# Float32r matmul kernel: other distances between stationary and moving tiles, modulo 128 bytes

## The chip, the cores and the metric

The kernel runs on one core of one Trainium2 chip. The metric is the device time of one execution in microseconds.

## The reference

The input x has shape (4, 512, 256, 4): 4 batches of 512 tokens, 256 channels, 4 slices. The computation, cut to what matters:

```python
h = einsum('bhid,oi,od->bho', x, weighted_sum, weight)            # token mixing
# attention block on xa = layernorm(h)
xn  = rmsnorm(xa, scale1)
q, k, v = split(xn @ qkv_w.T)                                     # 16 heads of 16
q, k = exp(-0.5*q*q), exp(-0.5*k*k)
kv  = einsum('bhnd,bhne->bhde', k, v)
z   = 1 / (einsum('bhnd,bhd->bhn', q, k.sum(2)) + 1e-6)
xa  = xa + gamma * (einsum('bhnd,bhde,bhn->bhne', q, kv, z) @ proj_w.T + proj_b)
mlp = gelu(rmsnorm(xa, scale2) @ conv1_w.T + conv1_b) @ conv2_w.T + conv2_b
h   = h + xa + gamma * mlp
# FFN in the frequency domain on layernorm(h)
h   = h + real(ifft(fft(layernorm(h)) @ w_complex)) + bias
```

## The kernel before, in words

Every large product is a split product. Each operand is held as two float32r tiles, a high part (a rounded copy, written by ScalarE) and a low part (the rest, by VectorE), and `split_mm` (lines 288 to 292) issues three matmuls into the same PSUM bank: high by high (L290), the low stationary tile by high (L292), high by the low moving tile (L291). Each matmul has a load of its stationary tile of 128 x 128 ahead of it; the moving tile has 256 or 512 columns.

```python
nc.tensor.matmul(bank_ap, w_hi, m_hi_, start=first, stop=False)
nc.tensor.matmul(bank_ap, w_lo, m_hi_, start=False, stop=False)
return nc.tensor.matmul(bank_ap, w_hi, m_lo_, start=False, stop=last)
```

The profile names tiles by what is written and read, and prints `ps<-moving,stationary`. A tile name without its number can stand for several tiles (`c_hi` is c1_hi or c2_hi).

The stages, with stationary and moving tile:

- Token mixing: the x halves (xhi_ring, xlo_ring) are stationary, the combined weights wtok_hi/wtok_lo move, 256 columns. The first batch (`first_tok_mix`, L310 to L321) follows its transfers depth by depth; the other three (`tok_mix`) run tile by tile, 24 matmuls a tile.
- Between tiles 2 and 3 of a batch's mixing the normalized tiles xn of the batch before are turned with 8 transposes (`turn`, L348) against `ident`, and split into xn_hi/xn_lo.
- k and v of a token tile: xn_hi/xn_lo stationary, qkv_hi/qkv_lo moving with 512 columns (L429 to L433). q: the same with 256 columns.
- kv (L455) and its product with proj (L494) are plain float32 and go through the array in two passes. Their turned result is split into g_hi/g_lo.
- Attention: the turned q, in the space of wtok_hi/wtok_lo, is stationary, g moves with 256 columns.
- conv1: c1_hi/c1_lo stationary, xn_hi/xn_lo moving with 512 columns. ScalarE writes gelu to x_ring's space, its halves go to the space of xhi_ring/xlo_ring.
- conv2: those halves stationary, c2_hi/c2_lo moving, 256 columns. FFN: xn_hi/xn_lo stationary, the 256 x 256 matrix m_hi/m_lo moving, 256 columns. m is made from the frequency weights by small float32 matmuls.

Each engine works through a list written out by hand, and counters (semaphores) tie the lists together: `xt` waits for ScalarE's `xn_ready`, conv1 waits for VectorE's `xn2lo_ready`, and so on. Mixing of batches 1 to 3 comes first, with the transposes of the batches before between its tiles; then qkv of batches 0 to 3, with the attention of earlier batches between its tiles; then conv1, conv2, turning and FFN of all batches, interleaved.

The tiles in SBUF are reserved by `sb(name, shape)` in the order of the code, and come to stand one behind the other. Two unused tiles of 16 float32 values (64 bytes) a partition stand among them, ahead of wtok_hi and of qkv_hi:

```python
wtok = sb("wtok", [P, D, CH * C])
sb("half_line_w", [P, HALF_LINE])
wtok_hi = sb("wtok_hi", [P, D, CH * C], F32R)
```

The sizes a partition, in the order of the code: x_ring, xhi_ring, xlo_ring, wtok, wtok_hi, wtok_lo 16384 bytes each; k 8192; v 8256; h, u 16384; xn 4096; xn_hi, xn_lo 16384; m_sb 2048; qk 4096; qkv_hi, qkv_lo 6144; proj 2048; c1 and c2 halves 4096 each; m_hi, m_lo 2048; vecs 32; gain 16; ident, warm 512; table_in 4; headmask 512; kv_masked, kvt 1024; neg_b 2048; row_sum, row_mean 16; ksum 8; g_hi, g_lo 2048. Slices of these tiles that a matmul of a split product takes start at whole multiples of 128 bytes from the tile's start.

Of the kernel before, what the change touches and what calls it, by code (L numbers as in the profile page):

```python
# [36 lines left out]
P = 128  # L37
# [35 lines left out]
LEAD_X_REST = LEAD_X_SECOND + T  # L73
LAST_PAIR = (B - 1, PAIRS - 1)
LAST_FFN_BANKS = (6, 6, 7, 2)
HALF_LINE = 16
WARM_UP = 9


def build(nc, lead, x, vec, chan, qkv_w, proj_w, conv1_w, conv2_w, out):  # L80
    with ExitStack() as ctx:
        def sb(name, shape, dt=F32):
            return ctx.enter_context(nc.sbuf_tensor(name, shape, dt))
# [10 lines left out]
        glo = xlo_ring[:, :, :].rearrange("p a n -> p (a n)").rearrange("p (r j n) -> p r j n", r=2, j=HT)  # L94

        wtok = sb("wtok", [P, D, CH * C])
        sb("half_line_w", [P, HALF_LINE])
        wtok_hi = sb("wtok_hi", [P, D, CH * C], F32R)
        wtok_lo = sb("wtok_lo", [P, D, CH * C], F32R)
        stage = wtok[:, :, :].rearrange("p a n -> p (a n)")  # L100
# [17 lines left out]
        u = sb("u", [P, B, TT, C])  # L118
        xn = sb("xn", [P, TT, C])
        xn2 = (xn[:, :, :], x_ring[:, 3, :].rearrange("p (t n) -> p t n", t=TT))  # L120
        xn_hi = sb("xn_hi", [P, B, CH, T], F32R)
        xn_lo = sb("xn_lo", [P, B, CH, T], F32R)
        lead_w = u[:, B - 1, :, :].rearrange("p t n -> p (t n)")[:, 0:CH * C + C]
# [2 lines left out]
        m_sb = sb("m_sb", [P, T])  # L126
        m_full = m_sb[:].rearrange("p (m n) -> p m n", m=CH)
        qk = sb("qk", [P, TT, C])
        sb("half_line_qkv", [P, HALF_LINE])
        qkv_hi = sb("qkv_hi", [P, CH, 3 * C], F32R)  # L130
        qkv_lo = sb("qkv_lo", [P, CH, 3 * C], F32R)
        proj = sb("proj", [P, CH, C])
# [1 line left out]
        c1_lo = sb("c1_lo", [P, CH, HID], F32R)  # L134
        c2_hi = sb("c2_hi", [P, HT, C], F32R)
        c2_lo = sb("c2_lo", [P, HT, C], F32R)
        m_hi = sb("m_hi", [P, CH, C], F32R)
        m_lo = sb("m_lo", [P, CH, C], F32R)
        vecs = sb("vecs", [P, V_END])
# [10 lines left out]
        row_sum = sb("row_sum", [P, 2, CH])  # L150
        row_mean = sb("row_mean", [P, 2, CH])
        ksum = sb("ksum", [P, CH])
        g_hi = sb("g_hi", [P, CH, C], F32R)
        g_lo = sb("g_lo", [P, CH, C], F32R)
        den = sb("den", [P, TT * CH * HPH])
# [1315 lines left out]
```

## Time and profile before

| | us |
|---|---|
| median of 3 runs | 188.83 (187.82 to 189.67) |
| profiled execution | 188.69 |
| its span, first to last instruction | 187.0 |
| TensorE matmuls busy | 181.5 (97%) |
| VectorE busy | 141.4 (76%) |
| ScalarE busy | 114.0 (61%) |
| GpSimd busy | 32.8 (18%) |

The span is what the trace covers; the profiled execution's own time is 1.7 us longer. Matmuls are pipelined and their ends are modelled, so their busy time says when TensorE had work, and the distance between starts says how fast it went through it. TensorE's mean granted clock is 1.000 of full.

### The profile page before, as it was taken

What the parts mean: (1) busy time and instruction counts of PE and PEld (TensorE: products, weight loads), DVE (VectorE), ACT (ScalarE), POOL (GpSimd) and SP (SyncE); (2) the same over time, 40 slices, a digit from 0 to 9 for tenths busy, and PEclk for the clock granted to TensorE, in tenths of its full rate; (3) what the DMA queues carried; (4) which work ended last, traced back from release to release, by engine and by line L of the source; (5) the groups of instructions that cost most, each with busy time, mean ns of one, the idle gap of its engine ahead of it and who ended that gap; (6) DMA issues with size and microseconds to landing.
All of it is one profiled execution on the core that took longest, in us unless ns stands there. A gap on an engine that the chain in (4) does not pass through costs nothing.

```text
span 187.0 us, 3490 instructions
## 1 busy us (share of the span) xinstructions
PE 181.5 (97%) x1346; PEld 171.1 (92%) x1346; DVE 141.4 (76%) x278; ACT 114.0 (61%) x224; POOL 32.8 (18%) x36
## 2 busy tenths in 40 slices
PE   7799999999999999999999999999999999999994
PEld 7699998999999898989988999888998999999993
DVE  0479765969698555983981996999884995898994
ACT  4096649967472895672387378999796633622220
POOL 3344050140611200000002000201130200020571
DMA  5986869737200000000000000000000001101106
GB/s 186 342 307 230 307 225 390 257 123 245 96 0 4 0 0 0 4 0 0 0 4 0 0 0 4 4 0 0 4 0 0 4 0 56 56 4 51 61 5 224
DMA packets 5200, 14.91 MB, mean 80 GB/s; under 512 B 704, under 2 KB 960, under 8 KB 5184
## 3 DMA queue, kind: packets, MB, share of 16 engines
q1 hardware_dynamic: 5184, 14.69, 22.1%
q8 instruction: 11, 0.18, 0.4%
q14 instruction: 5, 0.04, 0.1%
HBM read 12.59 MB, written 2.10 MB: 79 GB/s over the span
## 4 chain that ended last, share of the span: by engine, by line
PE 81%; DMA 6%; DVE 5%; ACT 2%; POOL 1%; SPq 1%; issue 1%
PE ps L290 18%; PE ps L291 18%; PE ps L292 18%; PE ps L348 7%; PE ps L433 4%; PE ps L429 4%; PE ps L431 4%; DMA x_ring<-lead 4%; PE ps L455 4%; DMA x_ring<-x 2%; DVE xlo_ring L1055 2%; PE ps L494 2%; POOL r L966 1%; SPq L250 1%; PE ps L405 1%; ACT xhi_ring L659 1%
## 5 line engine op out<-in xcount | busy, mean ns | idle before, releaser
L659 ACT ACTIVATE xhi_ring<-x_ring 128x512 fp32r<-128x512 f32 (+1 forms) x36 | 27.2, 770 | 6.0 <-DMA x_ring<-lead 3.6
L290 PE MATMUL ps<-wtok_hi,xhi_ring 128*128 128x256 f32 x96 | 26.9, 281 | 0.0
L292 PE MATMUL ps<-wtok_lo,xhi_ring 128*128 128x256 f32 x96 | 26.7, 278 | 0.0
L291 PE MATMUL ps<-wtok_hi,xlo_ring 128*128 128x256 f32 x96 | 26.7, 278 | 0.0
L659 ACT ACTIVATE xn_hi<-ps 128x512 fp32r<-128x512 f32 x24 | 13.1, 594 | 11.7 <-PE ps L348 11.7
L796 ACT ACTIVATE x_ring<-ps,vecs 128x512 f32<-128x512 f32 x16 | 11.0, 685 | 14.2 <-PE ps L292 14.0
L290 PEld LDWEIGHTS ps<-wtok_hi,xhi_ring 128*128 128x128 f32 x96 | 18.0, 188 | 0.0
L292 PEld LDWEIGHTS ps<-wtok_lo,xhi_ring 128*128 128x128 f32 x96 | 18.0, 188 | 0.0
L291 PEld LDWEIGHTS ps<-wtok_hi,xlo_ring 128*128 128x128 f32 x96 | 18.0, 188 | 0.0
L290 PE MATMUL ps<-c_hi,xhi_ring 128*128 128x256 f32 x64 | 18.0, 281 | 0.0
L291 PE MATMUL ps<-c_hi,xlo_ring 128*128 128x256 f32 x64 | 17.8, 278 | 0.0
L292 PE MATMUL ps<-c_lo,xhi_ring 128*128 128x256 f32 x64 | 17.7, 277 | 0.0
L971 POOL TENSOR_TENSOR r<-ss,minus_half 128x4 f32<-128x4 f32 x4 | 4.8, 1194 | 72.4 <-ACT xn L774 50.7
L1060 DVE TENSOR_TENSOR xlo_ring<-x_ring,xhi_ring 128x1024 fp32r<-128x1024 f32 x12 | 14.5, 1221 | 3.3 <-ACT xhi_ring L659 3.2
L1245 DVE TENSOR_TENSOR xlo_ring<-x_ring,xhi_ring 128x512 fp32r<-128x512 f32 x16 | 11.0, 688 | 7.2 <-ACT xhi_ring L659 7.1
L966 POOL TENSOR_TENSOR r<-st,minus_half 128x8 f32<-128x8 f32 x4 | 9.3, 2322 | 34.7 <-DVE st L1107 34.7
L728 ACT ACTIVATE k<-ps 128x256 f32<-128x256 f32 x16 | 6.1, 378 | 14.0 <-PE ps L433 13.8
L290 PE MATMUL ps<-xn_hi,c_hi 128*128 128x512 f32 x32 | 13.3, 417 | 0.2 <-DVE xn_lo L1239 0.2
L429 PE MATMUL ps<-qkv_hi,xn_hi 128*128 128x512 f32 x32 | 13.1, 408 | 0.0
L697 ACT ACTIVATE xn<-h,nm,r 128x256 f32<-128x256 f32 x16 | 8.3, 591 | 7.4 <-DVE nm L1112 7.4
L291 PE MATMUL ps<-xn_hi,c_lo 128*128 128x512 f32 x32 | 12.6, 394 | 0.0
L292 PE MATMUL ps<-xn_lo,c_hi 128*128 128x512 f32 x32 | 12.6, 394 | 0.0
(144 smaller groups left out, 543.9 us busy)
## 6 DMA issues: line engine op xcount, KB each, us to landing
x_ring<-x SPq DMA_DIRECT2D x12, 512.0 KB, 4.2
out<-h SPq DMA_DIRECT2D x7, 256.0 KB, 2.0
x_ring<-lead SPq DMA_DIRECT2D x3, 512.0 KB, 7.5
wtok<-conv_w SPq DMA_DIRECT2D x2, 512.0 KB, 4.4
wtok<-qkv_w SPq DMA_DIRECT2D x1, 768.0 KB, 5.4
x_ring<-lead SPq DMA_DIRECT2D x2, 256.0 KB, 4.5
k<-lead SPq DMA_DIRECT2D x1, 512.0 KB, 5.4
x_ring<-chan SPq DMA_DIRECT2D x1, 512.0 KB, 3.7
```

The source lines that it names most:

```text
L290: nc.tensor.matmul(bank_ap, w_hi, m_hi_, start=first, stop=False)
L291: nc.tensor.matmul(bank_ap, w_lo, m_hi_, start=False, stop=False)
L292: return nc.tensor.matmul(bank_ap, w_hi, m_lo_, start=False, stop=last)
L348: mm = nc.tensor.transpose(ps[:, bank, (c * PAIR + t) * P:(c * PAIR + t + 1) * P], tiles[:, PAIR * p + t, c * P:(c + 1) * P], ident[:])
L429: nc.tensor.matmul(ps[:, bank, :], xn_hi[:, b, c, rows], qkv_hi[:, c, C:3 * C], start=(c == 0), stop=False)
L431: nc.tensor.matmul(ps[:, bank, :], xn_hi[:, b, c, rows], qkv_lo[:, c, C:3 * C], start=False, stop=False)
L659: nc.scalar.activation(dst, src, ACT.Copy).then_inc(done, 1)
L697: nc.scalar.activation(xn[:, t, :], h[:, b, t, :], ACT.Identity, bias=nm1[:, b, 0, t:t + 1], scale=r1[:, b, 0, t:t + 1]).then_inc(xn_ready, 1)
L796: nc.scalar.activation(g[:, j, :], ps[:, CONV1_BANKS[(HT * b + j) % 2], :], ACT.Gelu, bias=vecs[:, V_CONV1B + j:V_CONV1B + j + 1]).then_in ...
L966: nc.gpsimd.tensor_tensor(r1[:, b].rearrange("p n t -> p (n t)"), st1[:].rearrange("p n t -> p (n t)"), minus_half[:], ALU.pow).then_inc(r ...
L1060: nc.vector.tensor_tensor(xlo_ring[:, d, :], x_ring[:, d, :], xhi_ring[:, d, :].bitcast(F32), ALU.subtract).then_inc(xlo_ready, 1)
L1245: nc.vector.tensor_tensor(glo[:, b % 2, j, :], g[:, j, :], ghi[:, b % 2, j, :].bitcast(F32), ALU.subtract).then_inc(gelo_ready, 1)
```

## The change

The two unused tiles of 64 bytes are replaced by five: 96 bytes ahead of wtok_hi, 96 ahead of xn_hi, 32 ahead of qkv_hi, 64 ahead of m_hi, 96 ahead of g_hi. Nothing else is changed: the same instructions stand in the same order on every engine.

```diff
--- before.py
+++ after.py
@@ -73,7 +73,7 @@
 LEAD_X_REST = LEAD_X_SECOND + T
 LAST_PAIR = (B - 1, PAIRS - 1)
 LAST_FFN_BANKS = (6, 6, 7, 2)
-HALF_LINE = 16
+QUARTER = 8
 WARM_UP = 9
 
 
@@ -94,7 +94,7 @@
         glo = xlo_ring[:, :, :].rearrange("p a n -> p (a n)").rearrange("p (r j n) -> p r j n", r=2, j=HT)
 
         wtok = sb("wtok", [P, D, CH * C])
-        sb("half_line_w", [P, HALF_LINE])
+        sb("gap_w", [P, 3 * QUARTER])
         wtok_hi = sb("wtok_hi", [P, D, CH * C], F32R)
         wtok_lo = sb("wtok_lo", [P, D, CH * C], F32R)
         stage = wtok[:, :, :].rearrange("p a n -> p (a n)")
@@ -118,6 +118,7 @@
         u = sb("u", [P, B, TT, C])
         xn = sb("xn", [P, TT, C])
         xn2 = (xn[:, :, :], x_ring[:, 3, :].rearrange("p (t n) -> p t n", t=TT))
+        sb("gap_xn", [P, 3 * QUARTER])
         xn_hi = sb("xn_hi", [P, B, CH, T], F32R)
         xn_lo = sb("xn_lo", [P, B, CH, T], F32R)
         lead_w = u[:, B - 1, :, :].rearrange("p t n -> p (t n)")[:, 0:CH * C + C]
@@ -126,7 +127,7 @@
         m_sb = sb("m_sb", [P, T])
         m_full = m_sb[:].rearrange("p (m n) -> p m n", m=CH)
         qk = sb("qk", [P, TT, C])
-        sb("half_line_qkv", [P, HALF_LINE])
+        sb("gap_qkv", [P, QUARTER])
         qkv_hi = sb("qkv_hi", [P, CH, 3 * C], F32R)
         qkv_lo = sb("qkv_lo", [P, CH, 3 * C], F32R)
         proj = sb("proj", [P, CH, C])
@@ -134,6 +135,7 @@
         c1_lo = sb("c1_lo", [P, CH, HID], F32R)
         c2_hi = sb("c2_hi", [P, HT, C], F32R)
         c2_lo = sb("c2_lo", [P, HT, C], F32R)
+        sb("gap_ffn", [P, 2 * QUARTER])
         m_hi = sb("m_hi", [P, CH, C], F32R)
         m_lo = sb("m_lo", [P, CH, C], F32R)
         vecs = sb("vecs", [P, V_END])
@@ -150,6 +152,7 @@
         row_sum = sb("row_sum", [P, 2, CH])
         row_mean = sb("row_mean", [P, 2, CH])
         ksum = sb("ksum", [P, CH])
+        sb("gap_g", [P, 3 * QUARTER])
         g_hi = sb("g_hi", [P, CH, C], F32R)
         g_lo = sb("g_lo", [P, CH, C], F32R)
         den = sb("den", [P, TT * CH * HPH])
```

## Rows read from the trace of the kernel before

**Rows 1.** The page: busy time of each engine, and the chain's shares.

```profile
PE 181.5 (97%) x1346; PEld 171.1 (92%) x1346; DVE 141.4 (76%) x278; ACT 114.0 (61%) x224; POOL 32.8 (18%) x36
...
PE 81%; DMA 6%; DVE 5%; ACT 2%; POOL 1%; SPq 1%; issue 1%
```

**Rows 2.** TensorE's waits: us in total, times, longest us.

```profile
PE ps L348 <- ACT xn L697: 0.3, 1, 0.3
PE ps L290 <- DVE xn_lo L1239: 0.2, 1, 0.2
```

**Rows 3.** Busy us (and count) by engine in one stretch, then clock, DMA.

```profile
30.40:184.00 153.60, 153.34 (x1123) 143.86 (x1124) 121.82 (x245) 96.97 (x198) 22.81 (x19) 1.00 0.11 38
```

**Rows 4.** The chain in order of time: start us, us, what.

```profile
16.91 4.28 DMA x_ring<-x
...
25.48 2.57 POOL r L966
...
29.77 0.59 ACT xn L697
...
30.41 0.66 PE ps L348 x4
...
42.38 0.87 PE ps L348 x8
```

**Rows 5.** Timeline, block starts on slow level: start us, us, engine, what.

```profile
33.74 0.28 PE L290 MATMUL ps<-wtok_hi,xhi_ring 128*128 128x256 f32 x1
...
42.22 0.27 PE L348 MATMUL ps<-ident,xn 128*128 128x128 f32 x1
...
181.30 0.28 PE L290 MATMUL ps<-m_hi,xn_hi 128*128 128x256 f32 x1
...
182.72 0.28 PE L290 MATMUL ps<-m_hi,xn_hi 128*128 128x256 f32 x1
```

**Rows 6.** Timeline, block starts on fast level.

```profile
45.81 0.28 PE L290 MATMUL ps<-wtok_hi,xhi_ring 128*128 128x256 f32 x1
...
53.98 0.38 PE L348 MATMUL ps<-ident,xn 128*128 128x128 f32 x2
...
171.16 0.28 PE L290 MATMUL ps<-c_hi,xhi_ring 128*128 128x256 f32 x1
...
173.89 0.27 PE L348 MATMUL ps<-ident,h 128*128 128x128 f32 x1
```

**Rows 7.** Timeline, 512-column blocks of qkv and conv1.

```profile
60.93 0.39 PE L429 MATMUL ps<-qkv_hi,xn_hi 128*128 128x512 f32 x1
...
65.05 0.27 PE L348 MATMUL ps<-ident,xn 128*128 128x128 f32 x1
...
162.92 0.40 PE L290 MATMUL ps<-xn_hi,c_hi 128*128 128x512 f32 x1
...
164.31 0.28 PE L290 MATMUL ps<-c_hi,xhi_ring 128*128 128x256 f32 x1
```

**Rows 8.** Matmul groups by line and shape: xcount, busy us, mean ns.

```profile
L290 PE MATMUL ps<-wtok_hi,xhi_ring 128*128 128x256 f32 x96 | 26.9, 281 | 0.0
...
L290 PE MATMUL ps<-c_hi,xhi_ring 128*128 128x256 f32 x64 | 18.0, 281 | 0.0
...
L290 PE MATMUL ps<-xn_hi,c_hi 128*128 128x512 f32 x32 | 13.3, 417 | 0.2 <-DVE xn_lo L1239 0.2
L429 PE MATMUL ps<-qkv_hi,xn_hi 128*128 128x512 f32 x32 | 13.1, 408 | 0.0
...
L290 PE MATMUL ps<-g_hi,wtok_hi 128*128 128x256 f32 x32 | 9.2, 287 | 0.0
```

**Rows 9.** VectorE subtractions by line and shape.

```profile
L1245 DVE TENSOR_TENSOR xlo_ring<-x_ring,xhi_ring 128x512 fp32r<-128x512 f32 x16 | 11.0, 688 | 7.2 <-ACT xhi_ring L659 7.1
...
L1049 DVE TENSOR_TENSOR wtok_lo<-wtok,wtok_hi 128x512 fp32r<-128x512 f32 x3 | 2.1, 686 | 0.0
```

**Rows 10.** Timeline, the last matmul.

```profile
184.01 0.28 PE L292 MATMUL ps<-m_lo,xn_hi 128*128 128x256 f32 x1
```

## Prediction

> **What bounds the kernel now.** I read the page first for who is busy: TensorE is busy for 181.5 us of the 187.0 us span and makes up 81% of the chain that ended last [rows 1]. That alone would leave room for waits, so I read TensorE's list of waits next: after its start, TensorE's matmuls wait for other engines only twice, 0.3 us before the first batch's turned tiles (ACT xn) and 0.2 us in the middle of conv1 of batch 1 (DVE xn_lo) [rows 2]. The table of stretches says the same: from 30.40 to 184.00 us matmuls cover 153.34 of 153.60 us, at full granted clock [rows 3]. The chain read in order of time shows the one stretch where TensorE is not the bound: up to 30.41 us it runs through a transfer of x, VectorE, GpSimd's power and ScalarE's normalization, and only then into TensorE [rows 4]. So the time is 30.4 us that data sets, 153.6 us that the issue of matmuls sets, and a tail of 3 us after the last matmul starts at 184.01 [rows 10].
>
> A busy TensorE doesn't say how fast it goes: a 256-column matmul is drawn 278 to 287 ns long [rows 8] and its neighbours overlap it. So I take the distance from one start to the next, over whole blocks. In the timeline the token mixing of batch 2, tiles 0 to 2 (3 tiles of 24 matmuls) goes from 33.74 to 42.22 us: 8.48 us / 72 = 117.8 ns each. The same three tiles of batch 3, same lines, same shapes, same offset of 64 bytes, go from 45.81 to 53.98: 8.17 / 72 = 113.5 ns. No wait lies in either. The slow level is also that of the last FFN tile pair, 12 matmuls from 181.30 to 182.72 (118 ns) [rows 5], the fast one that of conv2 of batch 3, 24 matmuls from 171.16 to 173.89 (114 ns) [rows 6]. Reading the starts of all blocks behind 30.4 us I count 360 of the 256-column matmuls near 118 ns and 336 near 113.5; a block keeps its level until another kind of work comes between. These four blocks are the ends of each list.
>
> The 512-column ones have no such clean levels: 18 of qkv from 60.93 to 65.05 are 229 ns each, 6 of conv1 from 162.92 to 164.31 are 232 ns [rows 7].
>
> **The change part by part.** It adds no instruction, no wait and no transfer; it moves start addresses. With tiles placed one behind the other and each start on a multiple of 32 bytes (my reading of how the names come out), the arithmetic on the sizes is: before, x_ring and its halves, h, u, xn and xn_hi/lo at 0 modulo 128; wtok_hi/lo, k, v, qkv, proj, c1, c2, m at 64; ident and g at 0. After, wtok_hi/lo, k and v at 96; h, u and xn at 32; xn_hi/lo at 0; qkv, proj, c1, c2 at 32; m at 96; ident at 32; g at 0. So each three-matmul split product goes from 64 apart to 96 (mixing, FFN, conv1) or 32 (qkv, conv2, attention), which is what the title says.
>
> How many feel it: 96 x 3 matmuls of mixing (216 of them behind 30.4 us), 64 x 3 of conv2, 32 x 3 each of q, attention and FFN: 216 + 192 + 288 = 696 of 256 columns; and 32 x 3 each of conv1 and of k/v, 192 of 512 columns [rows 8].
>
> The price of a step of 32 bytes is not in the trace, since all split products there are 64 apart. I bound it from both sides.
> - From below by streams of full rate: eight transposes of 128 float32 columns with their own loads take 0.87 us, 109 ns each [rows 4]. If no 256-column matmul took longer than that, and no 512-column one longer than twice that (218), the gain would be 360 x 8.8 + 336 x 4.5 = 4.7 us and 192 x 12.5 = 2.4 us, together 7.1 us.
> - The two levels give the nearest rows. All 696 on the fast one: 360 x 4.3 ns = 1.55 us less. All on the slow one: 336 x 4.3 = 1.45 us more.
> - From above I take the same distance again beyond the slow level, since one level more of the same size is the next thing that such a lock could give: 696 x 4.3 = 3.0 us on top, 4.4 us in all, and 192 x 5 ns = 1.0 us for the 512-column ones, 5.4 us together.
>
> The value I take is the first of the level rows, 1.5 us less. The reason is the two levels themselves: the same work with the same addresses has two stable speeds, so what decides is how the load of the next stationary tile and the stream of the moving tile stand to one another in time. At half a period apart (64 of 128), ahead and behind are the same thing, so a pair can lock on either side. A quarter apart breaks this symmetry. If it leaves one level, the one with fewer stalls is the one that holds, because a stalled stream slips until it stalls less. This is an inference; nothing before shows it.
>
> Other things that move, each costed at nothing. The mixing ahead of 29.43 us: 156 split matmuls, already at the fast level; being faster is worth nothing, since the second pair of transposes starts at 30.41 when ScalarE's xn is there [rows 4]; being slower by 4.3 ns each (0.67 us) would be hidden up to the 0.3 us that TensorE waits there [rows 2], and cost some 0.35 us. VectorE: a subtraction of 512 columns from two tiles 64 apart (wtok, wtok_hi) takes 686 ns and from two tiles 0 apart (x_ring, xhi_ring) 688 ns [rows 9], so its operands' distance costs nothing; xn, h and u at 32 against x_ring at 0 should not either. Transposes change from 0 apart to 32 for q and the ring's normalized tiles; there are 136 behind 30.4 and they run at 109 ns, so 4 ns on 48 of them is 0.2 us. k against v changes nothing, both move together.
>
> Where does a gain go? Behind 30.4 us TensorE is next to itself almost everywhere. The one thin place is 140.88 us, where conv1 of batch 1 already waits for xn_lo [rows 2]; what is saved between 113 and 140 us, about a sixth of the stretch, may turn into a longer wait there. I leave this at a loss of 0.1 to 0.2 us of the gain.
>
> Sum: profiled execution 188.69 us (187.0 span and 1.7 around it) - 1.55 + 0.15 = 187.3 us. The median of the runs, 188.83, is 0.1 above the profiled one, so I say **187.3 us**.
>
> The Trainium skill bears against all this. Its page TensorE: Matmul & The Clock Gate, in the steps of issuing a matmul, says that TensorE has two independent SBUF read ports and that loading the next weights takes no read bandwidth from the running matmul; and SBUF — State Buffer puts its lines at 16 bytes, of which 32, 64 and 96 are all whole multiples. By these rules the offset is irrelevant and the time stays at 188.8. The trace does not quite agree: two speeds, 113.5 and 117.8 ns, for the same instructions on the same tiles.
>
> **The rivals.**
> - *The excess largely goes.* The stall is a clash of the two read streams and 64 bytes is not its best distance. Then both levels fall towards the 109 ns of the transposes. Half of the 7.1 us bound: 3.5 us, 185.3 us. For it: no known work explains why 512 columns cost 229 to 232 ns and not 218 [rows 7]. Against it: the fast level is only 4.5 ns above the bound, so there may be no clash left in it.
> - *Slower.* The asymmetric distance leaves the slow level alone, or one beyond it. The place is the steady run of split products behind 30.4 us, the price 4.3 ns for each of the 336 that are fast now (1.45 us), and 5 ns for each of the 192 of 512 columns (1.0 us): 188.8 + 2.5 = 191.3 us. It decides once more than 8 in 10 of the matmuls end on the slow level and the 512-column ones rise with them. For it: conv2 is on the fast level in all but its last two tiles at 64, so there is something to lose there. Against: nothing ties 64 to the fast level, as mixing shows.
> - *Nothing but a new draw.* The bytes do not matter; which level a block gets is set by the instant at which it starts, and changes from run to run by itself: 188.8 us, within 0.8 either way. The three times before differ by 1.85 us, more than half of what separates all-fast from all-slow (3.0 us), which fits blocks that draw their level. This also stands for the case that the placement is not what I worked out. It is the rule of the skill's pages, stated above.
>
> **How the numbers follow.** My forecast (one level, the fast one) 0.36, at 187.3; excess goes 0.27, at 185.3; new draw 0.19, at 188.8; slower 0.18, at 191.3. What this kernel's measurement can tell from no change is about 1%, 1.9 us. My forecast lies 0.8% below, so somewhat over a quarter of its chance falls over 1% faster (0.10); the second gives nearly all of its own (0.26); the draw is within but for 0.02; of the slower case five sixths lie over 1% (0.15). Faster 0.36, within 0.47, slower 0.17. The range must reach to both outer cases: 183.8 (two thirds of the 7.1 us) to 191.3. The forecast's own range is 186.3 to 188.3.
>
> **What the changed profile would show.** Right: the same two windows of mixing both near 113.5 ns, q and attention as well, TensorE's total down by about 1.5 us and waits as they are. If the first rival holds, starts come 109 to 112 ns apart and the 512-column ones under 225. If the slower one, mixing at 118 or more throughout. If only the draw, blocks at 113.5 and at 118 in other places. The prediction is wrong if levels other than these appear with their size depending on the stage, for then the sign of the distance (96 or 32) matters, which I treated as equal; or if the gain of a stage is eaten by a wait that I do not list.

## The result, and the profile after

The changed kernel is slower. Its median is 191.16 us over 4 runs (190.73 to 191.49), that of the kernel before in the same rounds 189.19 us over 4 runs (187.82 to 189.67). The ratio is 1.0121 with a 95% interval of 1.0087 to 1.0154: 1.2% more, or 1.97 us, where I had forecast 187.3 us. The time lies outside the forecast's own range of 186.3 to 188.3 us, and near the slow end of the wide range of 183.8 to 191.3 us that was to cover the rivals as well.

One correction to what stands ahead of the prediction: wtok, wtok_hi and wtok_lo take 8192 bytes a partition each, not 16384. The places modulo 128 and 256 are unaffected. No trace prints an address, so the placement is worked out from the sizes; what supports it is scan16 below, where slices moved by 32 bytes inside a tile show the cycle of spacings of the changed kernel.

The page of the changed kernel has the same instructions, and more of the chain is TensorE's (compare [rows 1]). First its busy times with their share of the span and count, then the chain's shares by engine:

```profile
PE 184.4 (97%) x1346; PEld 173.9 (92%) x1346; DVE 142.0 (75%) x278; ACT 114.5 (61%) x224; POOL 32.9 (17%) x36
...
PE 93%; DMA 3%; DVE 1%; SPq 1%; ACT 0%; issue 0%
```

TensorE's waits of after (us in total, times, longest):

```profile
PE ps L565 <- POOL minus_half L939: 1.1, 1, 1.1
PE ps L396 <- DMA k<-lead: 0.7, 1, 0.7
PE ps L293 <- DVE xn_lo L1242: 0.2, 1, 0.2
```

The first two are at the start and have their like before. The 0.3 us that TensorE waited for the first normalized tiles [rows 2] is gone. The wait in conv1 is still 0.2 us. No new wait has come. The table of stretches, from the second pair of transposes to the last matmul (us of the stretch, busy us and count for PE, PEld, DVE, ACT, POOL, then clock, DMA share, GB/s):

```profile
30.62:186.10 155.48, 155.31 (x1126) 145.52 (x1124) 122.00 (x245) 96.14 (x197) 22.87 (x19) 1.00 0.10 35
```

It was 153.60 us before [rows 3] and is 155.48 now, covered by matmuls as tightly and at the same granted clock of 1.00. So 1.9 us of the loss are matmuls that follow one another more slowly. The profiled executions differ by 2.18 us (190.87 against 188.69): 1.88 here, 0.21 in the start of the stretch (30.62 against 30.41), and 0.1 behind it.

Now the block starts, in the timeline (start us, us, engine, what). The two windows of token mixing, three tiles of 24 matmuls each, that ran at 117.8 and at 113.5 ns before [rows 5, 6]:

```profile
33.94 0.28 PE L293 MATMUL ps<-wtok_hi,xhi_ring 128*128 128x256 f32 x1
...
42.58 0.27 PE L351 MATMUL ps<-ident,xn 128*128 128x128 f32 x1
...
46.34 0.28 PE L293 MATMUL ps<-wtok_hi,xhi_ring 128*128 128x256 f32 x1
...
54.97 0.38 PE L351 MATMUL ps<-ident,xn 128*128 128x128 f32 x2
```

8.64 us / 72 = 120.0 ns and 8.63 / 72 = 119.9 ns. This answers two questions at once: there is one level now, as I had argued, and it lies beyond both old ones, 2.2 ns over the slow level and 6.5 over the fast. Within a nanosecond, each block of mixing goes through one cycle of six spacings, 118 121 117 125 116 123 (sum 720), from behind its first matmuls to its last (the starts in the trace are whole nanoseconds; the lines shown here are rounded to 10). The blocks of conv2 and of the FFN that answer to those of [rows 5, 6]:

```profile
173.04 0.29 PE L293 MATMUL ps<-c_hi,xhi_ring 128*128 128x256 f32 x1
...
175.88 0.38 PE L351 MATMUL ps<-ident,h 128*128 128x128 f32 x2
...
183.33 0.29 PE L293 MATMUL ps<-m_hi,xn_hi 128*128 128x256 f32 x1
...
184.77 0.29 PE L293 MATMUL ps<-m_hi,xn_hi 128*128 128x256 f32 x1
```

conv2, now 32 apart, takes 2.84 / 24 = 118.3 ns where it took 113.8; the FFN, 96 apart, 1.44 / 12 = 120.0 ns where it took 118.3. And the 512-column blocks [rows 7], 18 matmuls of k/v at 32 and 6 of conv1 at 96 (modulo 128):

```profile
61.91 0.39 PE L432 MATMUL ps<-qkv_hi,xn_hi 128*128 128x512 f32 x1
...
66.11 0.38 PE L351 MATMUL ps<-ident,xn 128*128 128x128 f32 x2
...
164.57 0.39 PE L293 MATMUL ps<-xn_hi,c_hi 128*128 128x512 f32 x1
...
165.97 0.28 PE L293 MATMUL ps<-c_hi,xhi_ring 128*128 128x256 f32 x1
```

k/v has gone from 229 to 4.20 / 18 = 233 ns. This block of conv1 goes from 232 to 1.40 / 6 = 233 ns; over all 96 matmuls of conv1 the difference is 0.02 us. The groups by shape barely show any of it: the first group of mixing reads 285 ns instead of 281 [rows 8], since each bar is drawn with an overlap; only the distance from start to start has it in full.

```profile
L293 PE MATMUL ps<-wtok_hi,xhi_ring 128*128 128x256 f32 x96 | 27.4, 285 | 0.0
...
L295 PE MATMUL ps<-wtok_lo,xhi_ring 128*128 128x256 f32 x96 | 27.2, 283 | 0.0
```

### The profile page after: what moved, and what is told of

The parts are those of the page before. It is cut to its first block, busy times and chain, and to the rows that moved or that the text cites. A ratio compares the mean times of both kernels' runs of the same rounds, so it can differ in the third digit from the quotient of the medians.

```text
span 189.1 us, 3490 instructions
## 1 busy us (share of the span) xinstructions
PE 184.4 (97%) x1346; PEld 173.9 (92%) x1346; DVE 142.0 (75%) x278; ACT 114.5 (61%) x224; POOL 32.9 (17%) x36
## 4 chain that ended last, share of the span: by engine, by line
PE 93%; DMA 3%; DVE 1%; SPq 1%; ACT 0%; issue 0%
PE ps L293 20%; PE ps L295 20%; PE ps L294 20%; PE ps L351 7%; PE ps L436 4%; PE ps L432 4%; PE ps L434 4%; PE ps L458 4%; DMA k<-lead 3%; PE ps L396 2%; PE ps L497 2%; PE ps L313 2%; PE ps L324 2%; PE ps L320 2%; PE ps L408 1%; DVE xn_lo L1242 1%
## 5 line engine op out<-in xcount | busy, mean ns | idle before, releaser
L293 PE MATMUL ps<-wtok_hi,xhi_ring 128*128 128x256 f32 x96 | 27.4, 285 | 0.0
L295 PE MATMUL ps<-wtok_lo,xhi_ring 128*128 128x256 f32 x96 | 27.2, 283 | 0.0
L436 PE MATMUL ps<-qkv_hi,xn_lo 128*128 128x512 f32 x32 | 12.7, 396 | 0.0
L434 PE MATMUL ps<-qkv_lo,xn_hi 128*128 128x512 f32 x32 | 12.6, 394 | 0.0
```

The source lines that it names most:

```text
L434: nc.tensor.matmul(ps[:, bank, :], xn_hi[:, b, c, rows], qkv_lo[:, c, C:3 * C], start=False, stop=False)
L436: mm = nc.tensor.matmul(ps[:, bank, :], xn_lo[:, b, c, rows], qkv_hi[:, c, C:3 * C], start=False, stop=(c == CH - 1))
```

## The experiments

How they are read. For each kernel I add up the times from one matmul's start to the next, by stage, over the same stretch: from the second pair of transposes to the last matmul. From here on a matmul's "spacing" is the time from its start to the next one's, and "distance" is the address of the moving tile less that of the stationary one. The kernels were laid out, and their names given, modulo 128; the runs then showed that 256 is what counts. So all32, all96 and all0 have one distance modulo 128 only. Modulo 256 the distances, worked out from the sizes, are:

| kernel | mixing | k/v, q | attention | conv1 | conv2 | FFN |
|---|---|---|---|---|---|---|
| before | 64 | 64 | 64 | 192 | 192 | 64 |
| changed | 96 | 32 | 32 | 224 | 32 | 96 |
| all32 | 32 | 32 | 32 | 160 | 32 | 160 |
| all96 | 96 | 96 | 96 | 96 | 224 | 224 |
| all0 | 0 | 0 | 128 | 0 | 128 | 0 |
| mix96only | 96 | 64 | 192 | 192 | 64 | 64 |
| mix96_clean | 96 | 64 | 64 | 192 | 192 | 64 |
| rest_only | 64 | 32 | 32 | 224 | 32 | 96 |
| distance_112 | 112 | 64 | 112 | 64 | 112 | 112 |
| mix_ffn_112 | 112 | 64 | 64 | 192 | 192 | 112 |

In the diffs a gap of n is n float32 values, 4n bytes, a partition. Each kernel is set against the kernel before run in turn with it on the same chip (medians of before 188.47 to 188.83 us).

The sums in us (all from profiled executions):

| kernel | whole | mixing x216 | k/v x96 | q x96 | attention x96 | conv1 x96 | conv2 x192 | FFN x95 |
|---|---|---|---|---|---|---|---|---|
| before | 153.60 | 25.27 | 22.60 | 12.42 | 11.46 | 23.02 | 22.55 | 11.15 |
| changed | 155.47 | 26.16 | 22.87 | 12.32 | 11.49 | 23.04 | 23.04 | 11.55 |
| all32 | 154.72 | 25.57 | 22.87 | 12.27 | 11.50 | 23.12 | 22.92 | 11.43 |
| all96 | 155.79 | 26.16 | 22.89 | 12.35 | 11.73 | 23.09 | 23.17 | 11.41 |
| all0 | 155.58 | 26.15 | 22.56 | 12.41 | 11.68 | 22.88 | 23.42 | 11.50 |
| mix96only | 155.11 | 26.16 | 22.56 | 12.52 | 11.31 | 23.10 | 23.12 | 11.35 |
| mix96_clean | 154.54 | 26.16 | 22.61 | 12.26 | 11.45 | 23.07 | 22.63 | 11.36 |
| rest_only | 154.95 | 25.70 | 22.85 | 12.28 | 11.53 | 23.04 | 22.99 | 11.56 |
| all64_mod256 | 154.31 | 25.70 | 22.58 | 12.42 | 11.36 | 22.85 | 23.11 | 11.30 |
| all192_mod256 | 153.77 | 25.29 | 22.88 | 12.34 | 11.43 | 23.06 | 22.70 | 11.09 |
| distance_112 | 153.62 | 25.18 | 22.60 | 12.20 | 11.70 | 22.89 | 22.91 | 11.06 |
| mix_ffn_112 | 153.61 | 24.99 | 22.64 | 12.25 | 11.61 | 23.07 | 22.73 | 11.24 |

### One distance everywhere: all32, all96, all0

```diff
# all32 (all96: gap_w, gap_xn, gap_qkv 24, gap_g 8)
-        sb("half_line_w", [P, HALF_LINE])
+        sb("gap_w", [P, 8])
...
+        sb("gap_xn", [P, 8])
...
-        sb("half_line_qkv", [P, HALF_LINE])
+        sb("gap_qkv", [P, 8])
...
+        sb("gap_c1", [P, 16])
...
+        sb("gap_c2", [P, 16])
...
+        sb("gap_g", [P, 24])
# all0: neither half_line; gap_xn 16, gap_g 16
```

> All six kinds of split product at +32 bytes (moving minus stationary tile, modulo 128); nothing else is changed. Theory 1, the signed distance sets the spacing of a stage: mixing and FFN fall from the 120 ns of the changed kernel to the 117 to 118 ns that conv2, q and attention have there at +32, conv1 stays at 232; 696 x 117.5 against the mixture of 113.5 and 117.8 before gives about 1.0 us over before, 190.2 us. Theory 2, each block draws one of the two old levels and the distance is nothing: blocks at 113.5 and 118 mixed, 189.2 us. Theory 3, the harm comes from the other tiles that moved (xn, h, k at 32 or 96): those are at 96 here, and mixing stays at 120, 191 us.

all32 took 189.53 us (10 runs), ratio 1.0054 [1.0028, 1.0080], 0.7 us under the first theory's figure and nearest to it in its spacings. Mixing ran through short cycles such as 116 118 119, on average 116.7 to 117.7 ns. The two window ends in its timeline, three tiles as above:

```profile
33.55 0.28 PE L293 MATMUL ps<-wtok_hi,xhi_ring 128*128 128x256 f32 x1
...
42.03 0.27 PE L351 MATMUL ps<-ident,xn 128*128 128x128 f32 x1
```

8.48 / 72 = 117.8 ns.

> All six kinds at +96. Theory 1: conv2, q, attention rise from 117.4 to 120 ns as well, 384 x 2.6 = 1.0 us over the changed kernel, and the 512-column qkv matmuls move to what conv1 shows at 96 (232), 192.1 us. Theory 2: 189.2 us. Theory 3: as the changed kernel, 191.2 us, since xn, h and k are where they are in it.

all96 took 191.67 us (4 runs), ratio 1.0159 [1.0089, 1.0228]: not clearly more than the change itself, whose interval it overlaps. Mixing, q and attention ran at 120.0 ns. conv2, at 224 modulo 256, did not: all its blocks lie near 118 ns.

> All six kinds at distance 0. Theory 1: a level of its own, at or above that of 96 (120 ns) if 64 is the far point of 128 bytes, so 192 us or more. Theory 2: 189.2 us. If the stall is as small at 0 as at 64, the period of the effect is 64 bytes and not 128.

all0 took 191.26 us (4 runs), ratio 1.0144 [1.0076, 1.0212]. Mixing was at 120.0 ns again, but flat: 120 120 120 instead of a cycle. Its 512-column matmuls are the quickest of all distances once they have settled, 226 to 228 ns. The mixing has the three distances cleanly, and it says: 32 and 96 are two different prices, so the sign of the distance matters, and 0, which the two unused tiles of before avoid, costs as much as 96.

### Many distances in one kernel: scan16

The mixing reads its moving tile from a shifted start, another one for each of the 12 tiles, and so does k/v for each batch. Shapes, order and counts stay as they are, but other columns are mixed than in the reference, so the output of this scan and of the three below is not the reference's. Where a shifted slice would leave its tensor, at a tile's first or last three matmuls, it is taken 128 bytes further on or back (256 in scan256). The k/v slices have their distances modulo 128 only: 96 there is 224 modulo 256, and in scan4 and scan_order 80, 112, 120 and 104 are 208, 240, 248 and 232.

```diff
+MIX_DIST = [64, 96, 32, 0, 16, 48, 80, 112, 64, 96, 32, 0]
+QKV_DIST = [64, 96, 32, 0]
...
-                        wc = slice(i * C, (i + 1) * C)
+                        start = (d * CH + i) * C + (MIX_DIST[TT * (b - 1) + t] - 64) // 4
...
+                        wc = slice(start, start + C)
```

> The kernel before with the moving slices of mixing shifted inside their tile, so that each of the twelve tiles of batches 1 to 3 has its own distance: 64, 96, 32, 0, 16, 48, 80, 112, 64, 96, 32, 0 bytes; k and v of batches 0 to 3 at 64, 96, 32, 0. Wrong columns are mixed, so the output is not the reference's. Theory 1: the spacing changes at once where the distance changes, 113.5 or 117.8 at 64, 120 in the pattern 118 121 117 125 116 123 at 96, 117.5 at 32, and repeats at the second 64, 96, 32, 0; 16, 48, 80, 112 have values of their own. Theory 2: no tie between distance and spacing. Theory 3: all at 113.5 or 118, as no tile has moved.

One run, 189.51 us. Tiles of 24 matmuls each, at 64, 96, 32 (with the first transposes behind them), and then at 16 and its end:

```profile
21.97 0.28 PE L292 MATMUL ps<-wtok_hi,xhi_ring 128*128 128x256 f32 x1
...
24.80 0.28 PE L292 MATMUL ps<-wtok_hi,xhi_ring 128*128 128x256 f32 x1
...
27.67 0.28 PE L292 MATMUL ps<-wtok_hi,xhi_ring 128*128 128x256 f32 x1
...
30.48 0.27 PE L357 MATMUL ps<-ident,xn 128*128 128x128 f32 x1
...
34.23 0.28 PE L292 MATMUL ps<-wtok_hi,xhi_ring 128*128 128x256 f32 x1
...
36.96 0.28 PE L292 MATMUL ps<-wtok_hi,xhi_ring 128*128 128x256 f32 x1
```

2.83 / 24 = 117.9 ns at 64, 2.87 / 24 = 119.6 at 96, 2.81 / 24 = 117.1 at 32, 2.73 / 24 = 113.8 at 16. The spacing changes with the first matmuls of a tile, with no other work between. Every tile of this kernel lies where it lay before, so no neighbour that was moved can explain it, and the cycle at 96 is that of the changed kernel. What was moved is the start of the moving slice; whether it counts as an address or as a distance this run can't tell. 0 gave 120 flat, 48 and 80 118.3, and 112 settled at 113.4.

### Mixing alone, and the kernel before once more: mix96only, before_again

```diff
# mix96only
-        sb("half_line_w", [P, HALF_LINE])
+        sb("gap_w", [P, 24])
...
+        sb("gap_xn", [P, 24])
...
+        sb("gap_qkv", [P, 16])
...
+        sb("gap_g", [P, 8])
```

> Only token mixing goes to +96; q, k, v, attention, conv1, conv2 and FFN stay at 64 (g is moved along with wtok so that attention stays at 64). Signed distance: the mixing of all batches at 120.0 ns, its 384 matmuls 47.8 us against 46.2 before, of which 0.6 us lie ahead of the wait for the first batch's xn and are hidden; about 1.0 us longer than before, 189.8 us, and FFN, conv2 as before. Draw: same as before, 188.8 us.

190.60 us (7 runs), ratio 1.0111 [1.0078, 1.0144], 0.8 us over what I expected. Mixing is as in the changed kernel, 26.16 us. But the FFN rose by 0.20 us at an unchanged distance, and conv2 by 0.57 us, though its distance is still 64 modulo 128. One of its last blocks (24 matmuls):

```profile
172.79 0.28 PE L291 MATMUL ps<-c_hi,xhi_ring 128*128 128x256 f32 x1
...
175.62 0.27 PE L349 MATMUL ps<-ident,h 128*128 128x128 f32 x1
```

117.9 ns. What had changed is its distance modulo 256, from 192 to 64 (and that of attention from 64 to 192: 11.31 us instead of 11.46). This opened the question of the period.

> The kernel before, profiled once more. If the two levels at 64 bytes are drawn anew in each execution, the mixing tiles behind each group of transposes show another order of 118 and 113.5 ns than 118, 113.5, 118, and the time differs by up to 1.5 us. If they follow from the program, the same blocks have the same level.

The kernel before, unchanged: 187.58 us. Block by block the same levels as in the first profile, and the same 153.60 us over the stretch; what differs is when the stretch begins, 29.22 instead of 30.41 us, and that TensorE does not wait for xn ahead of it. Both executions ran their first batch on the fast level. So from the same first level the later ones seem to follow from the program; what another first level does is seen in shift_all_32.

### Steps of 4 bytes, and the order of entry: scan4, scan_order

```diff
# scan4
+MIX_DIST = [68, 72, 76, 60, 56, 92, 100, 28, 36, 4, 124, 84]
+QKV_DIST = [16, 48, 80, 112]
# scan_order
+MIX_DIST = [16, 64, 16, 16, 64, 112, 0, 112, 64, 112, 48, 112]
+QKV_DIST = [8, 24, 120, 104]
```

> Mixing tiles at 68, 72, 76, 60, 56, 92, 100, 28, 36, 4, 124, 84 bytes, k and v of the four batches at 16, 48, 80, 112; wrong columns are mixed. If what counts is the 16-byte line that a slice starts in, 68 to 76 behave as 64, 4 as 0, and 60, 56 as 48. If it is the time at which the two streams pass the same place, each step of 4 bytes gives a pattern of its own with levels between 113 and 120 ns.

189.68 us. Steps of 4 bytes each have a pattern of their own: 28 runs at 115.6 ns, 60 at 116.7, 76 at 116.8, 68 at 117.8, 72 at 119.2, 56 at 120 flat, 36 at 120.8, 4 and 84 at 122. On a grid of 16 bytes 68, 72 and 76 would be alike; they are not.

> Mixing tiles at 16, 64, 16, 16, 64, 112, 0, 112, 64, 112, 48, 112; k and v at 8, 24, 120, 104; wrong columns are mixed. In the first scan 16 and 112 ran at 113.4 ns, each in one tile only. If distance alone decides, every 16 and 112 here is at 113.4 from whatever comes before it. If the entry decides, 64 behind a fast 16 stays fast and some 16 or 112 behind transposes runs at 118.

189.04 us. At 64 the level goes with the entry: behind a block at 16 that alternated 119 114 it ran at 113.4, behind another at 16 with an uneven 118.8 it ran at 118, and behind 112 at 118 too. At 112 the spacing fell to 113.4 from each of four entries, two behind 64 and two behind transposes, after 6 to 11 matmuls (119 121 118 117 120 120 115 118 121 119 113 114 113 ...). 16 is not always fast: here its three blocks ran at 118.8, 118.7 and 116.8, where scan16 had 113.8.

### The period: all64_mod256, all192_mod256, scan256

```diff
# all64_mod256 (gap_w and gap_qkv for the two half_line tiles)
+        sb("gap_w", [P, 16])
...
+        sb("gap_xn", [P, 32])
...
+        sb("gap_qkv", [P, 16])
...
+        sb("gap_c1", [P, 32])
...
+        sb("gap_c2", [P, 32])
...
+        sb("gap_g", [P, 32])
# all192_mod256 (likewise)
+        sb("gap_w", [P, 48])
...
+        sb("gap_qkv", [P, 48])
...
+        sb("gap_c1", [P, 32])
...
+        sb("gap_c2", [P, 32])
# scan256
+MIX_DIST = [128, 144, 160, 176, 192, 208, 224, 240, 192, 64, 320, 192]
+QKV_DIST = [192, 128, 160, 224]
```

> Every split product at 64 bytes modulo 256 (the kernel before has conv1 and conv2 at 192 modulo 256, the other four at 64; modulo 128 both are 64). If the effect repeats every 128 bytes, conv2 stays at 114.7 ns and the time is that of before, 188.6 us. If it repeats every 256, conv2 and the FFN behind it go to 117.8 as they did when only mixing was meant to be moved, (192 x 3.1 + 95 x 2.2) = 0.8 us more, 189.4 us.

189.28 us (10 runs), ratio 1.0024 [1.0000, 1.0047]. conv2 rose to 23.11 us, as at 64 in mix96only.

> Every split product at 192 bytes modulo 256, which is 64 modulo 128. Period 128: as before, 188.6 us. Period 256: conv2 as before at 114.7, q and attention fall from 117.7 and 116.7 to about 114, mixing and FFN lose part of their 118 blocks; up to 1.3 us less, 187.3 us. Blocks behind transposes may stay at 118, as conv2's last one did.

188.95 us (10 runs), ratio 0.9999 [0.9972, 1.0026]: no gain, against my expectation. At 192 a block takes either level too, mixing of batch 2 the fast one and that of batch 3 the slow; and k/v, 233 ns at 192 against 229 at 64, loses 0.28 us.

> Mixing tiles at 128, 144, 160, 176, 192, 208, 224, 240, 192, 64, 320, 192 bytes; k and v at 192, 128, 160, 224; wrong columns are mixed. Period 128: 128 as 0 (120.0 flat), 160 as 32 (117), 224 as 96 (120.0 in the pattern 118 121 117 125 116 123), 144 and 240 as 16 and 112 (113.4). Period 256: 128 irregular about 119.5 and 224 about 118.2 (as conv2 showed at these), 192 at 113.4 and 320 as 64.

189.35 us. 128 runs unevenly at 118.5 ns and not flat at 120 as 0 does, and 224 (118.0) is not 96. With conv2 in the other two, this excludes a period of 128 bytes. 320 (64 more than 256) runs like 64, but at the 117.8 ns that 192 has here too, so it says little. That 256 is enough, and not 512, is seen elsewhere: attention in all0, 384 apart modulo 512, goes through the cycle 115 118 122 120 119 that the tile at 128 shows here, and conv2 takes 23.11 us at 64 modulo 512 (all64_mod256) and 23.12 at 320 (mix96only).

### The two halves of the change, cleanly: mix96_clean, rest_only

```diff
# mix96_clean: mixing at 96, all others as before modulo 256 (gap_qkv 16 for half_line_qkv)
-        sb("half_line_w", [P, HALF_LINE])
+        sb("gap_w", [P, 24])
...
+        sb("gap_xn", [P, 24])
...
+        sb("gap_c2", [P, 32])
...
+        sb("gap_ffn", [P, 32])
...
+        sb("gap_g", [P, 40])
# rest_only: mixing at 64, all others as in the change modulo 256 (gap_w and gap_qkv for the two half_line tiles)
+        sb("gap_w", [P, 16])
...
+        sb("gap_xn", [P, 32])
...
+        sb("gap_qkv", [P, 8])
...
+        sb("gap_ffn", [P, 16])
...
+        sb("gap_g", [P, 16])
```

> Mixing at +96, and all five other kinds exactly where they are before modulo 256 (conv1 and conv2 at 192, the rest at 64). Signed distance with period 256: mixing 120.0 ns, conv2 back at 114.7 and FFN at 115.5, so only the mixing's share, about 1.0 us over before, 189.8 us; the run that let conv2 slip from 192 to 64 took 1.1% more than before. Period 128, with the level of conv2 decided by what mixing leaves behind: again 1.1% more.

189.93 us (6 runs), ratio 1.0061 [1.0030, 1.0093]. The stretch is 0.94 us longer, mixing 0.89 of it. conv2, back at 192, has its fast blocks again; the one that answers to that of mix96only:

```profile
172.04 0.28 PE L293 MATMUL ps<-c_hi,xhi_ring 128*128 128x256 f32 x1
...
174.78 0.27 PE L351 MATMUL ps<-ident,h 128*128 128x128 f32 x1
```

2.74 / 24 = 114.2 ns, entry included.

> The other half of the change: mixing at 64 as before, the five others at the changed kernel's distances modulo 256 (qkv, attention, conv2 at 32, conv1 at 224, FFN at 96). Signed distance: conv2 117.4, FFN 119.9, k and v 233, q and attention within 0.3 of before: 0.48 + 0.40 + 0.27 - 0.07 = 1.1 us over before, 189.9 us; with the mixing's 1.0 us this gives the 2.0 to 2.3 us of the whole change. If the parts do not add, one of the two tells what they share.

189.70 us (9 runs), ratio 1.0054 [1.0032, 1.0076]. The stretch is 1.35 us longer, of which 0.43 is mixing, which in this execution ran at 64 on the slow level throughout; the rest is 0.93. The halves, 0.94 and 0.93, make 1.87 us, which is the whole change's 155.47 - 153.60. The medians add up nearly as well: 0.61% and 0.54% against 1.21%.

### Everything moved together: shift_all_32

```diff
+        sb("shift", [P, 8])
         x_ring = sb("x_ring", [P, D, CH * T])
```

> The kernel before with one unused tile of 32 bytes ahead of x_ring: every tile 32 bytes higher, all distances unchanged. If distances alone count, every block has the spacing of before, to the nanosecond pattern. If the address of a single stream counts, as 32 would then be its new residue, the patterns are those of other offsets.

188.33 us, one run. All addresses are 32 bytes further on. The other stages of the table take what they took before, to 0.05 us; mixing took 25.70 us, on the slow level from the first batch to the last.

```profile
33.00 0.28 PE L291 MATMUL ps<-wtok_hi,xhi_ring 128*128 128x256 f32 x1
...
41.48 0.27 PE L349 MATMUL ps<-ident,xn 128*128 128x128 f32 x1
```

8.48 / 72 = 117.8 ns. That is no effect of the 32 bytes: rest_only and all64_mod256, whose mixing lies as before, ran it on the slow level throughout as well, 25.70 us. And scans whose first batch is exactly that of before began it at 118 in three executions (scan16, scan4, scan256) and at 113 in one (scan_order). So mixing at 64 draws its level at the start. What decides the draw was not shown; the first matmuls wait for transfers and begin at another instant in each execution, which could be it. In the other stages, moving both tiles by 32 bytes changes nothing, so there the distance counts and not the place of one tile.

### Distances that settle fast: distance_112, mix_ffn_112

These try to use what the scans found. Pairs of tiles are made as one tile that starts 16 bytes late; small tiles that the kernel has anyway fill the gaps.

```diff
-        wtok_hi = sb("wtok_hi", [P, D, CH * C], F32R)
-        wtok_lo = sb("wtok_lo", [P, D, CH * C], F32R)
+        bn1 = sb("bn1", [P, TT, 6])
+        wtok_both = sb("wtok_both", [P, 2 * D * CH * C + 8], F32R)
+        wtok_hi, wtok_lo = (wtok_both[:, 4 + i * D * CH * C:4 + (i + 1) * D * CH * C].rearrange("p (a n) -> p a n", a=D)
+                     for i in range(2))
# the same for m (both kernels), c2 (distance_112), g (mix_ffn_112)
```

> A try at a faster kernel: mixing, attention, conv2 and FFN at 112 modulo 256, which in the scans ended at 113.4 ns from all five entries that it had, within 0 to 10 matmuls; q, k, v and conv1 at 64. If 112 attracts to the fast level, mixing, attention and FFN behind transposes lose their 118 blocks: 240 matmuls by 4.3 ns less transitions, about 0.7 us, conv1 0.17 us less; conv2 enters 16 times from conv1 and may lose 0.1. 188.0 us against 188.8. If 112 has the slow level too, no change. The signed-distance theory without levels has nothing to say between the two.

188.35 us (12 runs), ratio 0.9976 [0.9956, 0.9997]: 0.24% faster than the kernel before, the lowest median of these kernels. The interval ends at 0.9997, and with ten more kernels measured against before one of them could lie this far off by chance. The profile does not show the gain either: its stretch is 153.62 us, as before, since attention (+0.24) and conv2 (+0.36) give back what the other stages save. What could be left is that the first batch always reaches 113.4 ns, where before draws its level; this was not tested. Mixing fell to 113.4 ns in every batch:

```profile
33.18 0.28 PE L292 MATMUL ps<-wtok_both,xhi_ring 128*128 128x256 f32 x1
...
41.34 0.27 PE L350 MATMUL ps<-ident,xn 128*128 128x128 f32 x1
```

8.16 / 72 = 113.3 ns. Short blocks keep little of it, as up to 11 matmuls go by before they settle, and attention at 112 ran at 120 in three of its four blocks (119 121 in turn; 11.70 against 11.46 us).

> Mixing and FFN at 112 modulo 256, attention at 64 with both its tiles 16 bytes past a 32-byte boundary, q, k, v at 64, conv1 and conv2 at 192 as before. In the run with all four at 112 attention had a pattern of 119 and 121 ns of its own and conv2 spent 10 of its 12 matmuls a block on the way down. If distances are all that counts, attention is back at 11.46 us for its 96 (11.70 there), conv2 at 22.55 (22.91 there), and the work from the second pair of transposes to the last matmul takes 153.60 - 0.10 (mixing) - 0.09 (FFN) - 0.1 (what mixing lost to the 118 level when drawn so) = 153.2 to 153.4 us; 188.1 us, 0.3% less than before. If a start off the 32-byte boundary counts for itself, attention stays above 118 ns.

188.54 us (12 runs), ratio 0.9984 [0.9960, 1.0008], above the 188.1 that I expected. Mixing took 24.99 us, but attention, at 64 with both its tiles 16 bytes off, did not return to 11.46: 11.61, at 118.3 ns. So the distance is not all; where the tiles start within 32 bytes counts too. conv2, unmoved at 192, took 22.73 us and not 22.55, and the stretch is 153.61 us, no shorter than before.

### The changed kernel once more: changed_again

> The changed kernel once more. Before's first batches ran at 113.4 in two profiles, and the same instructions at the same addresses at 118 in two of the scans, so that level is drawn at the start. If 96 has one cycle of six spacings only, as every block of it so far, the mixing is again 26.16 us from the second pair of transposes on and that whole stretch 155.5 us; if it has levels too, some block will show another.

191.63 us, stretch 155.38, mixing 26.14 us, and the cycle 118 121 117 125 116 123 again in every block of mixing. At 96 no execution showed a second level.

## Why the prediction was wrong, by its steps

- **What bounds the kernel.** Right. TensorE is bound by itself behind 30.4 us, and the loss lies in the spacing of starts. Of the 1.97 us between the medians, 1.87 are in that stretch by the sums over the stages.
- **Which matmuls are touched.** Right: 696 of 256 columns, 192 of 512. With their measured prices: mixing +0.89 us, conv2 +0.49, FFN +0.40, k/v +0.27, attention and conv1 +0.05, q -0.10, and -0.13 in what is left, the transposes and small products.
- **The step that failed** is the one that chose the value: "A quarter apart breaks this symmetry. If it leaves one level, the one with fewer stalls is the one that holds, because a stalled stream slips until it stalls less." One level is what is left at 96, in every block of mixing of both profiles of the changed kernel. But it is 120.0 ns, not 113.4. The cycle of six is stable, slip or no slip: a stable lock need not be the cheapest one. In place of -1.55 us stands +1.87. The trace had two values for what a lock can cost at 64; I chose between these two, though both were measured at one distance modulo 128 and neither bounds another.
- **The sign.** I treated 32 and 96 as the same distance, and named this as what could make me wrong. Over the stretch all32 and all96 are 1.1 us apart. Even 64 and 192 are not the same for 512 columns (229 and 233 ns); the half-period symmetry from which I argued was of a period of 128, and it is 256. By that period the split products of before are not all 64 apart, as I had written: conv1 and conv2 are at 192.
- **The excess largely goes.** It does not: at none of the distances tried does a block of 256 columns settle below 113.3 ns or one of 512 columns below 226.
- **The slower rival** named the place and nearly the price: 191.3 us against 191.16, though partly by luck. It had 2.5 us more on a median of 188.8; measured are 1.97 on 189.19. Its terms were less good than its sum: 1.45 us for 256 columns (measured 1.71 with attention and q) and 1.0 us for 512 (measured 0.29: k/v +0.27, conv1 +0.02, which before ran at 192, near 233 already).
- **Nothing but a new draw.** It holds for mixing at 64, whose first batch falls on 117.8 or 113.4 from one execution to the next. In the stretch this is worth the 0.43 us between 25.70 and 25.27, of the 1.85 us by which the runs of before differ (in the two profiles of before mixing fell alike). It doesn't explain the change: at 96 every execution ran at 120.0, beyond both levels. The trace had shown two speeds for the same tiles; here the scans show that the place of the operands sets which speeds there are. The Trainium skill's rule (TensorE: Matmul & The Clock Gate, Step-by-step: what each phase is for) is that the next load "doesn't steal SBUF read bandwidth from the running matmul". As a statement on bandwidth it may stand. That placement is nothing to the time, as I had drawn from it, is contradicted by 113.4, 117.8 and 120.0 ns for the same matmuls at distances 64 and 96. Nor does the 16-byte cacheline that the Trainium skill names (SBUF — State Buffer, Specifications) account for it: 32, 64 and 96 are multiples of it and differ, and 68, 72 and 76, which all start inside one such line, differ as well.
- **The start.** I costed the 156 matmuls of mixing ahead of the stretch at 4.3 ns each if slower, 0.67 us, of which 0.3 would hide in the wait for xn. They took 18.80 us instead of 17.78, 6.5 ns each, having begun 0.27 us earlier, at 11.38; the wait is gone and the stretch begins 0.21 us later. This fits, but does not measure the term: the start of the stretch moves by itself, 29.22 or 30.41 us in the two profiles of before (the first of these without the wait too) and 30.62 or 31.41 in those of the change.

What stays open is the mechanism. That the load of the next stationary tile and the moving stream meet in something that repeats every 256 bytes fits these runs, but none shows that the load takes part; which part of the chip it is, why a start 16 bytes into its 32 matters, and why a clash at 96 settles into that cycle, nothing here shows. An experiment with matmuls that reuse their stationary tile, and so have no load beside the stream, would tell whether the load is the partner; it was not made.

## What to carry to other kernels

Where a profile shows TensorE busy all the time, take the spacing from one start to the next over whole blocks before believing that nothing is left: here the same instructions took 113.4 to 122 ns by nothing but operand placement. Don't reason about which distance is good; read matmuls at many distances in one kernel (one run gave 12 of them), signed and over 256 bytes, and watch which spacing a block settles to from several entries. Then move tiles in whole 256 bytes when you edit anything ahead of them, since an unused tile shifts all that stand behind it. Don't expect much: with one load for each matmul, the whole range seen here was 1.6% slower to 0.2% faster, and no placement found was clearly better than the one that the kernel had.

## What the runs showed of the hardware

- With a load of a new stationary tile for each matmul, 256 float32r columns follow one another after 113.4 ns at best; 64 and 192 bytes have two stable levels, 113.4 and 117.8, mostly kept until other work comes between; 0 gives 120.0 flat, 96 gives 120.0 in a cycle of six, 32 about 117, 4 and 84 give 122. 112 was the one distance that always found 113.4 in mixing, within 11 matmuls of every entry.
- 512 columns: 226.7 ns at 0, 229 at 64, 233 at 32 and 192, 235 at 240. The ranking is not that of 256 columns.
- The distance counts modulo 256 bytes, in steps as small as 4. It is not all: with both tiles starting 16 bytes into 32, attention at 64 took 118.3 ns in every block and never 113.4.
- Executions of one program differ by up to 1.9 us: before_again started the steady stretch 1.2 us earlier than the first profile of the same kernel, with the same 153.60 us behind it.
